# Softmax row sums moved from ScalarE's accumulator to ones-matmuls on TensorE

**Profile.** One profiled execution on the slowest core, in us unless ns is written; L12 is line 12 of the kernel. 1 busy time (PEld: TensorE's weight loads), 2 busy tenths in 40 slices (PEclk: granted clock), 3 DMA queues, 4 the chain that ended last, 5 costly groups with the idle time before them and its releaser, 6 DMA issues.

```text
span 2207.0 us, 20946 instructions; the slowest of 8 cores (2194.7 to 2207.0 us)
## 1 busy us (share of the span) xinstructions
PE 1446.0 (66%) x6149; PEld 574.5 (26%) x6244; DVE 777.5 (35%) x1498; ACT 617.9 (28%) x1644; POOL 91.1 (4%) x175
## 2 busy tenths in 40 slices
PE   0357659999983456344544554555394999999992
PEld 0023224444431111111111111111141444444441
DVE  0331038181715444443222211111135226364526
ACT  0311002020303000246566675666203302020200
POOL 1000100000014000000000000000100000000000
PEclk9979879999996787755555555555597999999996
DMA  9714930403037011035466576566822031413231
GB/s 207 137 48 135 203 100 20 143 9 145 1 119 117 16 27 18 10 62 111 91 115 114 106 131 127 107 113 126 149 97 87 10 115 67 132 64 120 82 110 57
DMA packets 319247, 206.73 MB, mean 94 GB/s; under 512 B 288778, under 2 KB 293002, under 8 KB 306850
## 3 DMA queue, kind: packets, MB, share of 16 engines
q1 hardware_dynamic: 293586, 104.28, 22.7%
q0 software_dynamic: 24400, 92.72, 16.1%
q10 hardware_dynamic: 1152, 8.39, 1.3%
HBM read 125.76 MB, written 25.25 MB: 68 GB/s over the span
## 4 chain that ended last, share of the span: by engine, by line
PE 49%; DMA 15%; DVE 15%; ACT 10%; issue 6%; another core or an unknown queue 3%; DVEq 1%; POOL 0%; ACTq 0%; SPq 0%; POOLq 0%
PE pb L468 18%; PE pb L414 14%; ACT WB L790 9%; DMA WB<-WB 8%; PE pb L684 5%; DVE acc L362 4%; PE pb L841 3%; PE pb L567 3%; DMA Q<-wprojT 2%; DMA R_t<-r_d 1%; ACT Q L420 1%; PE pb L706 1%; PE pb L762 1%; DVEq L59 1%
## 5 line engine op out<-in xcount | busy, mean ns | idle before, releaser
L414 PE MATMUL pb<-Q,WB 128*128 128x512 bf16 x2006 | 453.2, 383 | 78.8 <-DVE Q L390 51.6
L468 PE MATMUL pb<-HB,Q 128*128 128x512 bf16 x2008 | 447.7, 382 | 49.9 <-DMA Q<-wprojT 33.2
L790 ACT ACTIVATE WB<-pb,ncb 128x512 bf16<-128x512 f32 (+3 forms) x640 | 389.7, 643 | 240.1 <-PE pb L767 118.5
L420 ACT ACTIVATE Q<-pb 128x512 bf16<-128x512 f32 x256 | 152.8, 597 | 749.4 <-PE pb L414 665.0
L762 PE MATMUL pb<-WB,Q 64*128 64x512 bf16 (+3 forms) x320 | 151.0, 494 | 252.4 <-ACT WB L790 246.9
L414 PEld LDWEIGHTS pb<-Q,WB 128*128 128x128 bf16 x2048 | 199.2, 98 | 331.7 <-issue 103.8
L468 PEld LDWEIGHTS pb<-HB,Q 128*128 128x128 bf16 x2048 | 200.5, 98 | 297.2 <-issue 62.4
L423 DVE TENSOR_TENSOR HB<-Q 128x512 bf16<-128x512 bf16 x256 | 105.0, 424 | 191.4 <-ACT Q L420 184.6
L767 PE MATMUL pb<-WB,Q 64*128 64x512 bf16 (+3 forms) x320 | 156.5, 511 | 0.0
L684 PE MATMUL pb<-WB 128*64 128x512 bf16 x544 | 122.8, 626 | 41.6 <-DMA WB<-WB 41.5
L775 DVE TENSOR_TENSOR pb<-pb,tri 128x128 f32<-128x128 f32 x256 | 76.7, 300 | 207.1 <-PE pb L767 192.8
(11 more groups left out here) (95 smaller groups left out, 828.8 us busy)
## 6 DMA issues: line engine op xcount, KB each, us to landing
Q<-wp POOLq DMA_DIRECT2D x56, 1024.0 KB, 5.1
X<-xin SPq DMA_DIRECT2D x8, 1024.0 KB, 39.6
WB<-wfcT POOLq DMA_DIRECT2D x8, 1024.0 KB, 49.3
Q<-wprojT POOLq DMA_DIRECT2D x32, 256.0 KB, 13.8
wp<-Q SPq DMA_DIRECT2D x8, 1024.0 KB, 8.4
wf<-WB ACTq DMA_DIRECT2D x8, 1024.0 KB, 19.5
WB<-wf POOLq DMA_DIRECT2D x8, 1024.0 KB, 19.2
xout<-X SPq DMA_DIRECT2D x32, 256.0 KB, 2.3
```

The costliest lines, as they stand in the source:

```text
L414: P.emit("T", lambda E, par=par, dc=dc, fc=fc: E.matmul(PB[par][:], wfc_t(dc, fc), xn_t(dc)[:], start=(dc == 0), stop=(dc == DC - 1)), inc ...
L420: P.emit("A", lambda E, par=par: E.activation(hh_t(par)[:], PB[par][:], AF.Relu), inc=("a_rl", 1))
L468: st=st, sp=sp: E.matmul(PB[dc][:], wpe_t(par, fcl, dc), h_t(fc), start=st, stop=sp), inc=mark)
L790: b=(bA, bB)[hl], pc=pc, g=g, po=po: E.activation(p2_t(par, pc, hl, N), PB[b][:, 0:N], AF.Exp, bias=ncb[:, pc:pc + 1], scale=1.0, accum_ou ...
```

**Timings so far.**

- median of 2 runs: 2217.13 us (2210.57 to 2223.69)
- profiled execution, its own time: 2208.59 us
- its span on the slowest core: 2207.0 us
- PE busy: 1446.0 us (66%)
- DVE busy: 777.5 us (35%)
- ACT busy: 617.9 us (28%)
- chain that ended last, by engine: PE 49%, DMA 15%, DVE 15%, ACT 10%, issue 6%
- chain that ended last, by line: L468 18%, L414 14%, L790 9%, DMA WB<-WB 8%, L684 5%

**Task.**

```python
q = (layer_norm(x) * gamma) @ Wq          # 16 heads of 64
k, v = split(x @ Wkv)                     # one head of 64 each
sim = einsum('bhid,bjd->bhij', q, k) * SCALE
sim = where(j > i, -max, sim)             # causal
attn = softmax(sim)                       # exp(sim) / row sum of exp(sim)
out = einsum('bhij,bjd->bhid', attn, v)
out = out.reshape(B, S, 1024) @ Wo
```

**Patch.** ScalarE's exponential no longer has an accumulator output. In `emit_av` each matmul by V is followed by one with a column of ones on the same moving tile; its single output row goes to partition 0, 32, 64 or 96 of the PSUM bank that the other parity of query tile uses for its output. `emit_msc` copies the four rows to SBUF, writes them to a DRAM buffer and reads them back as two rows in bf16, both on GpSimd's DMA queue. The `e2` matmul then spreads the sums, and VectorE takes the reciprocal of the 128 x 512 tiles. `emit_msc` is issued right behind `emit_av` and no longer after the scores of the next unit. The transposes by `ident`, the wait of the scores for the copied scale, and the load of `ident` fall away.

```diff
@@ emit_av
             if jb == 0:
-                P.wait("T", "v_msc", max(0, 2 * (qt - 1)))
+                P.wait("T", "v_msc", max(0, 2 * qt))
+                P.wait("T", "v_mc", max(0, 2 * qt))
...
                                    vb_t(jc), rhs,
                                    start=st, stop=sp, skip_group_check=True,
-                                   tile_position=(0, hl * 64)),
+                                   tile_position=(0, hl * 64)))
+                        c = (half * 2 + hl) * 32
+                        P.emit("T", lambda E, rhs=rhs, c=c, obs=obs,
+                               st=st, sp=sp: E.matmul(
+                                   PB[obs][c:c + 1, 0:512],
+                                   ones[:, 1:2], rhs,
+                                   start=st, stop=sp, skip_group_check=True,
+                                   tile_position=(0, c)),
                                inc=("t_av", 1) if lastmm else None)
@@ emit_msc
-            P.emit("V", lambda E, po=po: E.tensor_reduce(
-                rs16[:], sacc[:, po:po + 64].rearrange("p (g j) -> p g j", j=4),
-                axis=mybir.AxisListType.X, op=ALU.add))
-            P.emit("V", lambda E: E.reciprocal(rs16[:], rs16[:]),
-                   inc=("v_rs", 1))
-            P.wait("T", "v_rs", qt + 1)
-            P.wait("T", "a_ex")
-            for pc in range(NP):
-                P.emit("T", lambda E, pc=pc, mb=spb: E.transpose(
-                    PB[mb + pc // 4][0:2, (pc % 4) * 128:(pc % 4) * 128 + 128],
-                    rs16[:, pc * 2: pc * 2 + 2], ident),
-                    inc=("t_mst", 1) if pc == NP - 1 else None)
...
+            P.wait("V", "t_av", lastu)
+            P.wait("V", "g_ms1", 16 * qt)
+            for ci, c in enumerate((0, 32, 64, 96)):
+                P.emit("V", lambda E, c=c, obs=obs: E.tensor_copy(
+                    acc[c:c + 1, 0:512], PB[obs][c:c + 1, 0:512]),
+                    inc=("v_sc", 1) if ci == 3 else None)
+                P.drain("V")
+            P.wait("G", "v_sc", qt + 1)
+            P.emit("G", lambda E, qt=qt: E.dma_start(
+                out=sums_d[qt:qt + 1, :],
+                in_=bass.AP(acc, 0, [[32 * 512, 4], [1, 512]])),
+                inc=("g_ms1", 16))
+            P.wait("G", "g_ms1", 16 * (qt + 1))
+            P.wait("G", "t_msm", qt)
+            P.emit("G", lambda E, qt=qt: E.dma_start(
+                out=r2_t(0, 1024),
+                in_=bass.AP(sums_d.tensor, qt * 2048,
+                            [[512, 2], [1024, 2], [1, 512]])),
+                inc=("g_ms2", 16))
+            P.wait("T", "g_ms2", 16 * (qt + 1))
+            P.wait("T", "v_sc", qt + 1)
             for half in range(2):
-                P.emit("T", lambda E, half=half, mb=spb: E.matmul(
-                    PB[mb + half][:, 0:512], e2[:], r2_t(half * 512, 512),
+                P.emit("T", lambda E, half=half, obs=obs: E.matmul(
+                    PB[obs + half][:, 0:512], e2[:], r2_t(half * 512, 512),
...
+            def recip_msc(E, half, obs):
+                with nc.allow_low_precision(reason="elementwise 1/s tile"):
+                    return E.reciprocal(msc_t(half * 512, 512),
+                                        PB[obs + half][:, 0:512])
             for half in range(2):
-                P.emit("V", lambda E, half=half, mb=spb: E.tensor_copy(
-                    msc_t(half * 512, 512), PB[mb + half][:, 0:512]))
-                P.drain("V")
+                P.emit("V", lambda E, half=half, obs=obs:
+                       recip_msc(E, half, obs), inc=("v_mc", 1))
+                P.drain("V")
@@ main loop
-                    P.wait("T", "v_mc")
...
                                    p2_t(par, pc, hl, N), PB[b][:, 0:N],
-                                   AF.Exp, bias=ncb[:, pc:pc + 1], scale=1.0,
-                                   accum_out=sacc[:, po + g * 4 + jb:
-                                                  po + g * 4 + jb + 1]),
+                                   AF.Exp, bias=ncb[:, pc:pc + 1], scale=1.0),
                                inc=("a_ex", 1))
...
-                if pend_msc is not None:
-                    emit_msc(pend_msc)
-                    pend_msc = None
                 if pend_av is not None:
                     pqt, pjb, pu = pend_av
                     emit_av(pqt, pjb, pu)
                     pext = (pqt + 1) * 128
                     if pjb == (pext + 511) // 512 - 1:
-                        pend_msc = pqt
+                        emit_msc(pqt)
                 pend_av = (qt, jb, u)
```

More of the change, by code:

```diff
@@ L83, in build_program @@
     nc_d = nc.dram_tensor("nc_d", [1, 8], F32, kind="Internal").ap()
+    sums_d = nc.dram_tensor("sums_d", [16, 2048], F32, kind="Internal").ap()
     wp16 = nc.dram_tensor("wp16", [8 * 128, 4096], BF16, kind="Internal").ap()
@@ L588, in attention @@
                 P.drain("V")
-        P.wait("S", "v_apa")
-        P.emit("S", lambda E: E.dma_start(out=ident, in_=identd), inc=("s_tri", 16))
         P.wait("S", "v_vt")
@@ L647, in attention @@
         P.wait("A", "s_c", 32)
-        P.wait("A", "s_tri", 16)
-        P.wait("T", "s_tri", 16)
         P.wait("V", "g_tri", 16)
@@ L668, in emit_av @@
             ob = 4 if qt % 2 == 0 else 6
+            obs = 6 if qt % 2 == 0 else 4
             P.wait("T", "s_tr", tr_done[u])
@@ L692, in emit_msc @@
             ob = 4 if qt % 2 == 0 else 6
-            spb = 2 * (1 - (P.val("t_s") // 2) % 2)
-            P.wait("V", "a_ex", ex_done[qt])
-            po = (qt % 2) * 64
-            P.emit("V", lambda E, po=po: E.tensor_reduce(
-                rs16[:], sacc[:, po:po + 64].rearrange("p (g j) -> p g j", j=4),
-                axis=mybir.AxisListType.X, op=ALU.add))
-            P.drain("V")
-            P.emit("V", lambda E: E.reciprocal(rs16[:], rs16[:]),
-                   inc=("v_rs", 1))
@@ L702, in emit_msc @@
-            P.drain("V")
-            P.wait("T", "v_rs", qt + 1)
-            P.wait("T", "a_ex")
-            for pc in range(NP):
-                P.emit("T", lambda E, pc=pc, mb=spb: E.transpose(
-                    PB[mb + pc // 4][0:2, (pc % 4) * 128:(pc % 4) * 128 + 128],
-                    rs16[:, pc * 2: pc * 2 + 2], ident),
-                    inc=("t_mst", 1) if pc == NP - 1 else None)
-            P.wait("V", "t_mst", qt + 1)
-            P.emit("V", lambda E, mb=spb: E.tensor_copy(
-                r2_t(0, 512), PB[mb][0:2, 0:512]))
@@ L713, in emit_msc @@
[L713 to L716, removed]
+            obs = 6 if qt % 2 == 0 else 4
+            lastu = unit_of[(qt, ((qt + 1) * 128 + 511) // 512 - 1)] + 1
+            P.wait("V", "t_av", lastu)
[5 more added lines that the diff above has]
+                P.drain("V")
@@ L717, in emit_msc @@
+            P.wait("T", "g_ms2", 16 * (qt + 1))
+            P.wait("T", "v_sc", qt + 1)
             for half in range(2):
-                P.emit("T", lambda E, half=half, mb=spb: E.matmul(
-                    PB[mb + half][:, 0:512], e2[:], r2_t(half * 512, 512),
-                    start=True, stop=True), inc=("t_msm", 1) if half else None)
+                P.emit("T", lambda E, half=half, obs=obs: E.matmul(
+                    PB[obs + half][:, 0:512], e2[:], r2_t(half * 512, 512),
+                    start=True, stop=True, skip_group_check=True),
+                    inc=("t_msm", 1) if half else None)
@@ L725, in emit_msc @@
                 P.drain("V")
-            P.emit("V", lambda E: E.engine_nop(), inc=("v_mc", 1))
-            P.wait("V", "t_av", unit_of[(qt, ((qt + 1) * 128 + 511) // 512 - 1)] + 1)
             for half in range(2):
@@ L740, in attention @@
             jbn = (ext + 511) // 512
-            par = qt % 2
-            po = par * 64
-            if pend_msc is not None:
-                emit_msc(pend_msc)
-                pend_msc = None
-            P.wait("V", "a_ex")
-            P.emit("V", lambda E, po=po: E.memset(sacc[:, po:po + 64], 0.0),
-                   inc=("v_sz", 1))
             for jb in range(jbn):
@@ L782, in attention @@
                     P.wait("A", "t_s")
-                    if jb == 0 and pc == 0:
-                        P.wait("A", "v_sz")
                     if u >= 2 and pc == 0:
@@ L787, in attention @@
                     for hl in range(2):
-                        g = pc * 2 + hl
-                        P.emit("A", lambda E, hl=hl, par=upar, jb=jb, N=N,
-                               b=(bA, bB)[hl], pc=pc, g=g, po=po: E.activation(
+                        P.emit("A", lambda E, hl=hl, par=upar, N=N,
+                               b=(bA, bB)[hl], pc=pc: E.activation(
                                    p2_t(par, pc, hl, N), PB[b][:, 0:N],
-                                   AF.Exp, bias=ncb[:, pc:pc + 1], scale=1.0,
-                                   accum_out=sacc[:, po + g * 4 + jb:
-                                                  po + g * 4 + jb + 1]),
```

(1 more changed line is left out.)

**After the run.** Slower: a run takes 20.0% more time than it did.

The changed kernel takes 2666.47 us (median of 11 runs, 2651.68 to 2744.61) where the kernel before takes 2220.6 us on the same chip: a ratio of 1.2002, 95% interval 1.1958 to 1.2046, so 20% slower. The direction was forecast; the size was not, for the range ended at 2460 us.

The account below looks back on a forecast made before the run. It took alternating DMA transposes and matmuls by V to bound the attention. Terms 123 + 75 + 15 - 30 gave about +180 us, about +155 with part of the ones-matmuls overlapped: 2370 us, range 2255 to 2460 us.

Parts of the forecast that it names:

- The step that failed: In the attention's matmuls by V: each added ones-matmul costs its neighbours' 0.227 us, as it streams the same 512 columns.
- the term of 123 us: In the attention: 544 ones-matmuls at 0.227 us each add about 123 us, less if they run beside their neighbours.
- The end of a query tile: Copies and two DMA trips replace some 4.5 us: 8 to 11 us on the path per tile, net 55 to 100 us.
- the cover: At a query tile's end: the transpose already under way covers part of the 7 to 13 us standstill.
- the write to DRAM: At a query tile's end: one of two dependent DMA trips, priced at 2.3 to 5.1 us each.
- The gains for ScalarE: In the early query tiles, with short transposes: the change gives back some 30 us of ScalarE's time.
- mostly off the path: ScalarE runs beside the transpose, so the removed accumulator reads, at most 3.6 us of a full unit's 16, lie mostly off-path.
- transpose and matmuls by V do set the pace by turns: In the attention: the chain of waits alternates between a unit's DMA transpose, 11.48 us, and 16 matmuls by V, 3.63 us.
- The delay before the projection by Wo: At the last query tile: the load of Wo sits behind both trips on GpSimd's queue, about 15 us.
- The strongest other way: Ones-matmuls nearly free and trips hidden by the transpose: about 2150 us; chance of faster by over 2% was 0.10.
- The higher clock that it named: Within the strongest other way: busier TensorE is granted a higher clock, making the ones-matmuls nearly free; about 2150 us.

**Why the prediction was right in direction and too low.**

**Main cause: alternating two tile widths on TensorE.** Each matmul by V has a stationary operand of 64 columns and was followed by a ones-matmul with one column. In this alternation TensorE runs practically one matmul at a time: each weight load starts within 0.1 us of the end of the matmul before it, and matmuls follow at 0.54 us at a granted clock of 0.50 and at 0.32 us at 1.00. Before, 16 matmuls by V took 3.63 us, or 0.227 us each, because they overlap in pairs; with the ones in between, a full unit takes 12.3 us on average. Summed over the 40 units, these bursts of TensorE took 123 us before and 428 us after, 306 us of the 451 us by which the attention grew. With the same matmuls put in another order, V first and then the ones, the kernel fell from 2666.47 to 2400.47 us and the bursts to 172 us. With the alternation kept and only the output half of the array exchanged it stayed at 2647.35 us; with the ones made 64 columns wide as well it fell to 2420.86 us. Added alone to the kernel before, the alternating ones-matmuls raised it from 2217.25 to 2536.93 us. The Trainium skill's page TensorEngine Tiling (Array Packing), Key Properties, says that TensorE is drained when the tiling mode changes, and not when only the tile does; these runs agree, if a stationary operand of one column counts as another mode than one of 64, which no row of a trace names. They show the price here: 0.32 to 0.54 us a matmul, and the lost overlap.

**The step that failed.** The prediction priced a ones-matmul at the 0.227 us of its neighbours, 123 us in all, "less if they run beside their neighbours". 0.227 us was not the time of one matmul but the pace of overlapping pairs, and the chain's "x16" hid that; the page before has 626 ns for one. The insertion not only adds 544 matmuls but takes the overlap from the 544 that were there, so the term of 123 us measured 306 us. The weight loads of the trace before, two every 0.43 us, would have shown the overlap; that the insertion ends it, only the runs show.

**The end of a query tile was under-priced too.** The prediction put four copies and two DMA trips at 7 to 13 us of standstill, let the transpose under way cover part of it, which left 8 to 11 us on the path, and took off the 4.5 us that the change removes: a net 55 to 100 us. Measured, TensorE stood still 13.1 us per tile, the upper end, and none of it was covered: with both trips taken out the standstill fell by 157.7 us in all, and the kernel by 164 us to 2502.38 us. From the first copy to the end of the spreading matmuls one end takes 14.4 us, (14.4 - 4.5) x 16 = 158 us net. Two terms were off, the cover and the write to DRAM. The write was put at 2.3 to 5.1 us from large transfers of other stages, and its median is 6.2 us. The transpose does not hide it but lengthens it: at 15 of 16 tile ends a transpose was issued 3.6 to 3.9 us before the write, and the write landed only 0.2 to 1.9 us before that transpose did. At the last tile, with no transpose, it took 1.74 us. Another 0.5 and 0.6 us go to issuing the two trips.

**The gains for ScalarE were taken back.** The prediction gave back 30 us in the early tiles. From the first scores to those of the fifth query tile the kernel before took 76.2 us, and with alternation and trips both out it still took 80.9 us. ScalarE's busy time did fall, from 617.9 to 561.1 us, and by the shares of the chain that ended last so did the exponentials' part in the attention, from about 197 to 120 us; so ScalarE's work had not been mostly off the path, as the prediction had it. But on the same chain the two reciprocals of 3.36 us per tile, in place of two copies of 0.69 us, have about 40 us in the changed kernel, all of them before 1300 us, and these the prediction did not price; the transposes went from about 168 to 202 us. No run separates these. With both costs out the kernel took 2241.75 us, still above the 2217.25 us of the kernel before.

**What held.** Within a query tile, transpose and matmuls by V do set the pace by turns, so work added to the matmuls lands on the path. The delay before the projection by Wo was put at 15 us: from the end of the last transpose to the first matmul by Wo it was 19.1 us before (1580.01 to 1599.15) and 37.1 us after (2014.37 to 2051.42), so 18 us, some 9 of which are the longer last burst, behind which the load of Wo now waits too. The terms as measured, 306 us for the bursts, 158 us for the ends of tiles and the other 9 us of this delay, add to 473 us where the attention grew by 451; some 20 us came back elsewhere, and no run tells where. The strongest other way, ones-matmuls that run beside the matmuls by V, came about in the run with one tile width and in none that alternates two; the prediction gave it about 2150 us, which does not follow from its own terms, for 2217 - 73 - 30 is 2114. The higher clock that it named came, and did not make up for the lost overlap. The granted clock over the attention, after:

```profile
960.00:2036.00 1076.00, 579.45 (x1712) 140.34 (x1712) 228.79 (x344) 331.63 (x608) 19.26 (x34) 0.67 0.35 65
```

and before (busy us and counts of PE, PEld, DVE, ACT and POOL, then the clock, the DMA share and GB/s):

```profile
960.00:1585.00 625.00, 309.21 (x1287) 95.78 (x1286) 130.51 (x343) 382.16 (x1203) 3.03 (x6) 0.57 0.61 113
```

It rose from 0.57 to 0.67 of full speed, nearer the 2.4 GHz level, and still a matmul of the alternation at a granted clock of 1.00 took 0.32 us, more than the 0.227 us of one in the overlapping stream at 0.50.

**What to carry to other kernels.**

Look at the weight loads before pricing an added matmul by its neighbour's mean: loads that run ahead in pairs say that the neighbours overlap, and here a matmul of another tile width between them ended that for both kinds. Keep matmuls of one width together, or give the odd one the width of the others; here the order alone was worth about 260 us, and the common width 227 us. A small DMA on the path has to be priced with the traffic that runs beside it, and a chain of copies, two DMAs and a matmul per tile can cost as much as the busy time that it was meant to save: here 158 us net, where the accumulator reads had 143.6 us of ScalarE.

**What the runs showed of the hardware.**

- The ones-matmuls, grouped, are cheap: 16 of them, one column wide at four positions, took 1.84 us, 0.115 us each, at a granted clock of 0.50. One of them is recorded with about 0.5 us (mean 501 ns), so about four run together.
- The write of the four rows of sums (8 KB) took 6.18 us with a transpose issued 3.6 us before it that landed 11.6 us after its issue, and 1.74 us at the last query tile, when no transpose was left. At the first two tiles, with shorter transposes (7.7 and 9.3 us to landing), it took 3.6 and 5.5 us. The Trainium skill's page DMA: Bandwidth & Descriptors, Anatomy of one DMA, gives about 2 us as the fixed cost of a DMA on this path; the trace agrees for the DMA that runs alone, and shows three times that beside the transposes.
- The reciprocal of a 128x512 tile took 3.36 us on VectorE where a copy of that shape took 0.69 us, 4.9 times as long.
- Without the accumulator, exponentials follow in pairs at 1.14 us; with it, at 1.33 us. So a read of 0.2 us in the trace costs only some 0.1 us of ScalarE's pace, the rest overlaps.
